# Weight-strip transfers issued from ScalarE instead of SyncE in the first stage of an eight-core macaron block

**Trace summary.** One profiled execution on the slowest core, in us unless ns is written; L12 is line 12 of the kernel. 1 busy time (PEld: TensorE's weight loads), 2 busy tenths in 40 slices (PEclk: granted clock), 3 DMA queues, 4 the chain that ended last, 5 costly groups with the idle time before them and its releaser, 6 DMA issues. The chain is left out here.

```text
span 5188.0 us, 34731 instructions; the slowest of 8 cores (5131.8 to 5188.0 us)
## 1 busy us (share of the span) xinstructions
PE 2706.3 (52%) x10855; PEld 1125.3 (22%) x10855; DVE 1705.2 (33%) x2399; ACT 1258.7 (24%) x1457; POOL 222.4 (4%) x203
## 2 busy tenths in 40 slices
PE   1111057465555736666665865843217556457465
PEld 0000023122222212222222322320002222223222
DVE  3222232423343222322331431325532332432334
ACT  1111133233323322023113103101113223223232
POOL 0000000000000011111012002100000000000000
PEclk8555578778787878888888889976558777678687
DMA  3333400101000041231232132141130010010000
GB/s 107 130 128 123 151 0 1 65 0 65 0 17 16 1 118 33 73 83 39 65 81 49 29 102 55 27 125 69 37 113 0 17 49 0 17 49 1 33 1 33
DMA packets 358786, 272.80 MB, mean 53 GB/s; under 512 B 271541, under 2 KB 273617, under 8 KB 358610
## 3 DMA queue, kind: packets, MB, share of 16 engines
q1 hardware_dynamic: 358610, 270.59, 17.4%
HBM read 192.96 MB, written 77.59 MB: 52 GB/s over the span
## 5 line engine op out<-in xcount | busy, mean ns | idle before, releaser
L206 PE MATMUL p1pH<-p1xnp,p1cw 128*128 128x512 bf16 x1536 | 403.8, 431 | 160.2 <-ACT p1xnp L97 87.9
L206 PE MATMUL p4pH<-p4xnp,p4cw 128*128 128x512 bf16 x1536 | 406.0, 433 | 154.2 <-ACT p4xnp L97 86.1
L206 PE MATMUL ptr<-idf,x0t 128*128 128x128 f32 x256 | 57.3, 394 | 436.1 <-DMA x0t<-hs 336.4
L206 PEld LDWEIGHTS p1pH<-p1xnp,p1cw 128*128 128x128 bf16 x1536 | 163.4, 108 | 405.0 <-issue 270.4
L206 PEld LDWEIGHTS p4pH<-p4xnp,p4cw 128*128 128x128 bf16 x1536 | 164.0, 108 | 400.0 <-issue 279.7
L97 DVE TENSOR_SCALAR p4crow<-row,c 1x512 bf16<-1x512 f32 x24 | 12.8, 533 | 651.8 <-ACT row L97 651.8
L206 PE MATMUL pA_<-xn_p,wq_strip 128*128 128x512 bf16 x512 | 139.1, 424 | 166.5 <-DVE xn_p L97 108.3
L206 PE MATMUL p4pG<-p4h,p4cw 128*128 128x512 bf16 (+1 forms) x816 | 190.2, 388 | 57.2 <-ACT p4h L97 57.2
L97 DVE TENSOR_SCALAR p1crow<-row,c 1x512 bf16<-1x512 f32 x24 | 12.8, 533 | 620.7 <-ACT row L97 620.7
L206 PE MATMUL p1pG<-p1h,p1cw 128*128 128x512 bf16 (+1 forms) x816 | 183.8, 379 | 58.1 <-ACT p1h L97 58.1
L97 ACT ACTIVATE row<-row 1x512 f32<-1x512 f32 x80 | 50.3, 628 | 661.2 <-DVE row L97 658.8
(11 more groups left out here) (218 smaller groups left out, 4400.5 us busy)
## 6 DMA issues: line engine op xcount, KB each, us to landing
x_sb<-x2f SPq DMA_DIRECT2D x12, 2048.0 KB, 8.9
x0t<-hs SPq DMA_DIRECT2D x8, 2048.0 KB, 8.7
x0f<-stg SPq DMA_DIRECT2D x8, 2048.0 KB, 7.7
x_sb<-x1f SPq DMA_DIRECT2D x8, 2048.0 KB, 9.3
wq_strip<-awq SPq DMA_DIRECT2D x64, 256.0 KB, 3.1
wk_strip<-awk SPq DMA_DIRECT2D x64, 256.0 KB, 3.1
wq_strip<-awm SPq DMA_DIRECT2D x64, 256.0 KB, 3.3
wo_strip<-awo SPq DMA_DIRECT2D x64, 256.0 KB, 3.5
```

What stands on the lines that cost most here:

```text
L206: i = getattr(e, name)(*a, **kw)
```

**Timings so far.**

| what | us |
|---|---|
| time before, median of 2 runs | 5268.0 (5180.16 to 5355.84) |
| the profiled execution's own time | 5189.6 |
| its span on the slowest core (the 8 cores: 5131.8 to 5188.0) | 5188.0 |
| busy over the span: PE / DVE / ACT | 2706.3 / 1705.2 / 1258.7 |
| granted TensorE clock, mean of each core | 0.763 to 0.769 |
| P0's share of the span (up to the first load of the feed-forward pass) | 552.8 |
| ScalarE busy in the stretch 130 to 500 | 59 of 370 |
| DMA, from 200 to 260: share of the 16 engines, GB/s | 0.39, 135 |

**Computes.**

```python
x = x + 0.5 * ffn(layernorm(x))     # coupling net, three cycles, with a global net on the mean over the sequence
x = x + attn(layernorm(x))          # causal linear attention in chunks of 128, plus a memory term
x = x + 0.5 * ffn(layernorm(x))
# attn:  q, k, v = h @ w_q.T, h @ w_k.T, h @ w_v.T ; sigma(q) @ memory ; output @ w_o.T
# ffn:   global_context = x.mean(axis=1);  gf = global_net(global_context)
#        3 times: tf = coupling_net(out); out = out + coupling(gf, tf) * twist(out)
```

**Patch.** Both transfers of a strip, its load and its store, are issued by ScalarE, on which the strip's cast runs. The waits, the buffers, the order of the strips and their place among the blocks stay as they are. Block loads and stores stay on SyncE.

```diff
-                            @blk.sync
-                            def _(q, kt=kt, slot=slot, free_at=free_at, wsrc=wsrc,
+                            @GS(blk)
+                            def _(s, kt=kt, slot=slot, free_at=free_at, wsrc=wsrc,
                                   sw=sw):
                                 if free_at is not None:
-                                    q.wait_ge(s_wcast_a.h, free_at)
-                                q.dma_start(out=wstage_a[:, slot, :],
+                                    s.wait_ge(s_wcast_a.h, free_at)
+                                s.dma_start(out=wstage_a[:, slot, :],
                                             in_=wsrc[kt * 128:(kt + 1) * 128, :])\
                                     .then_inc(sw.h, 16)
...
-                            @blk.sync
-                            def _(q, kt=kt, bslot=bslot, wc=s_wcast_a.v, wdst=wdst,
+                            @GS(blk)
+                            def _(s, kt=kt, bslot=bslot, wc=s_wcast_a.v, wdst=wdst,
                                   sst=sst):
-                                q.wait_ge(s_wcast_a.h, wc)
-                                q.dma_start(out=wdst[kt * 128:(kt + 1) * 128, :],
+                                s.wait_ge(s_wcast_a.h, wc)
+                                s.dma_start(out=wdst[kt * 128:(kt + 1) * 128, :],
                                             in_=wcast_bf[:, bslot, :]).then_inc(sst.h, 16)
```

**Effect.** Change in run time: -2.3%.

The changed kernel took 5068.34 us, median of 11 runs (5061.63 to 5356.55), against 5255.01 us for the kernel before, median of 10 (5174.01 to 5472.65). Both medians contain runs in which the cores of one die got a lower clock; the comparison leaves them out and gives a ratio of 0.9774, 95% interval 0.9749 to 0.9799: 2.3% faster. The profiled execution took 5071.09 us where the one before took 5189.6.

The account below looks back on a forecast made before the run. The prediction took the first stage to be bound by one in-order chain, not an engine. Six periods from 68.6 to 54 us give 88 us, the stretch behind block 7 gives 9: 5189.6 - 97 = 5093 us, range 5045 to 5165.

Parts of the forecast that it names:

- The next block's load is no longer the last wait, the next square waits for the six strips: First stage: the next load lands 14.2 us after issue, about 35 us into the period; the next square awaits all strips.
- The strips start 12.4 us into the period: First stage: strips start once the reciprocal deviation is out, 12.4 us into the period, 8.2 us earlier than the store.
- the contention term: First stage: 6 us a period, an estimate, added for two or three strips running beside 4 MB of block traffic.
- 6 x 5.9 us, and 6 for the strips beside the block traffic: First stage: six serial strips at 5.9 us plus 6 us beside block traffic; with 12.4 before them, a 54 us period.
- Behind block 7 9 us less: After the last block's square: mean row's copy, before at 48.0 us, comes after 12.4 + 24 + 3, 9 us less.
- Nothing else moves: Later stages: they and their granted clock should stay as they are.
- the side of 2% to which it gave 0.53: Whole kernel: time within 2% of before, chance 0.53; faster by over 2% had 0.44, slower 0.03.
- The strongest way to end slower: First stage: block traffic holds every strip's load to 14.2 us; strip about 16 us, period 108 us, time about 5420 us.

**Why the prediction was right, and which terms were off.**

**The cause of the gain.** Before, one in-order queue, SyncE's, carried two chains that have nothing to do with each other: the blocks (store, next load) and the strips (load, wait for the cast, store, six times). Each period of the first stage was their sum, 68.6 us on average. With the strips' transfers issued by ScalarE the two chains overlap and a period is 52.7 us. Six periods and the stretch behind the last block make 106.9 us, which is 90% of the 118.5 us between the two profiled spans (5188.0 and 5069.5). The measured ratio is 0.9774 (0.9749 to 0.9799).

**The two parts of the overlap were measured apart.** With the block load merely put ahead of the strips on SyncE a period was 64.7 us; with the strips on ScalarE but the block load held back until they were through it was 59.5 us; with both freedoms 52.7. So the parts alone are worth 3.8 and 9.1 us, and together 15.9, which is 3.0 more than their sum. Most of that is the price of the block load: ahead of the strips in their own queue it put the first cast 7.5 us later, while on the other queue it lengthened the stretch from the first to the last cast by 4.8 us (37.1 against 32.3 with the load held, means of six periods). Neither part is indispensable: with only the strips' loads on ScalarE the block load stayed behind the strips and a period was 53.3 us, because each next strip's load then went out while the cast was still running; with only the strips' stores there, the strips had no early start and it was 49.5.

**It is mainly the waits in the queue, not faster transfers.** Block loads went from 8.7 to 17.2 us from issue to landing, and a strip that met a block store and a block load waited 12.48 us instead of 4.6; only the first strip's load, which now goes out ahead of the block store, landed sooner (4.1 us instead of 8.6). With the strip loads left on SyncE and only the stores, which bring the waits for the casts, given to ScalarE, the kernel reached a ratio of 0.974 (0.9721 to 0.9760). The Trainium skill, DMA: Bandwidth & Descriptors, Issuing engines are not separate DMA queues, says that transfers from different issuers run on the same 16 DMA engines and interleave, so that issuing from several saves only the sequencer's time to start them. The slower landings above agree with the first half. The second half falls short here: two issues of mostly 0.33 to 0.45 us a strip are 4 to 5 us a period, and 15.9 were gained, because the waits for the casts, behind which the block load had stood, left SyncE's queue with them. How much of it a single queue would give, with all six strip loads and the block load issued ahead of the first wait for a cast, was not run.

**"The next block's load is no longer the last wait, the next square waits for the six strips".** Right: all six later squares were released by the last strip's cast. The load took 17.2 us instead of the 14.2 that the prediction took from the longest load before; no square waited for it.

**"The strips start 12.4 us into the period".** Right for the first period (12.2), too long for all others: 9.3 us. The prediction moved the block load off the chain but left VectorE's work behind the square. The block has landed long before its square runs, so VectorE's cast (2.29 us) and first sum (4.41 us) are over by then, and only the second sum stands between the square and the deviation. Some 3 us in each of five periods and in the last stretch, about 18 us in all: this is the largest missed term, and by the same arithmetic the one that took the gain over 2%, though the prediction had said that the contention term alone decides that.

**"6 x 5.9 us, and 6 for the strips beside the block traffic".** Six strips at 5.9 us and 6 us for those beside the block traffic: 41.6 forecast, 43.2 measured in the period from block 3 to 4 and 42.8 in the mean. A free strip takes 5.7 to 6.4 us and one of the six is delayed by 7.9 us. The prediction thought of two or three strips with a small delay each; it is one with a large one, for the simple reason that the next load isn't issued before it has landed. The term was 1.2 us a period too small, 7 us in six periods, so it hid some of the 18 us above.

**"Behind block 7 9 us less".** The copy of the mean row, with which the stretch behind the last block ends, was forecast 9 us sooner behind that block's square; 11.4 measured, again through the earlier deviation.

**"Nothing else moves".** Right within the noise. On the slowest core the span behind the first stage was 4635.2 us before and 4623.6 after, with the same number of TensorE instructions in each later stage and granted clocks that agree to two digits there (0.77, 0.82, 0.74). But this difference belongs to that core: on the eight cores of the same two profiles it goes from 18.0 us less to 8.2 us more, and its mean is 3.9 us less (4607.2 and 4603.3). The first stage alone ended 101.7 to 110.9 us earlier on every core, 106.6 in the mean, of the 110.4 by which the mean span fell.

The forecast gain, 97 us down to 5093, was too small by about a fifth of the 118.5 us measured, and the side of 2% to which it gave 0.53 was the wrong one, narrowly (2.3%, with an interval from 2.0 to 2.5). The mechanism was right; that the time came out as near as it did owes something to the short contention term, which took 7 us off the miss. The strongest way to end slower, every strip delayed to 16 us, did not come about: the block traffic is over 18 us after the store's issue, and only one of the six strips in a period was issued and waited for wholly beside it. Its price, 5420 us, also leaves out the four strips behind block 7, by the same sum about 31 us more.

**What to carry to other kernels.**

List, for each in-order queue, which independent chains it carries, and look for waits in it whose result only one of them needs: a period that is the sum of two chains can become nearly the longer of the two when the wait moves to the engine that ends it (here 68.6 to 52.7 us). Moving only the transfer that needs the wait (here the store behind the cast) can be enough, and was better here than moving both (49.5 against 52.7 us a period), since the loads left behind could then be issued together. When a load comes off the chain, redo the arithmetic of the work that had been queued behind it, for that leaves the chain as well.

**What the runs showed of the hardware.**

- ScalarE issues a transfer while its own cast still runs: the load at 153.46 us, the cast from 153.38 to 154.43. An issue placed behind a wait for that cast loses this, about 1 us a strip (38.4 against 32.4 us for six, both beside one block store).
- Two transfers issued 0.6 us apart on one queue landed in order: a 0.5 MB load behind a 2 MB store and a 2 MB load took 16.4 us. On the other queue, issued 3.0 us behind the block store and 2.6 us behind the block load, such a load took 12.0 us and landed 2.5 us ahead of the block load.
- In the kernel with only the strips' stores on ScalarE, eight transfers, 7 MB (one 2 MB store, six 0.5 MB loads, one 2 MB load) were through in 28.9 us: 7.3 million bytes, about 254 GB/s on that queue, where the whole period before moved 131 GB/s.
